# Five written orders in place of one estimated order, and a gated weighing in column halves

### Which lines change?

It has two parts.

**The order.** Each engine gets a list of its own, a hexadecimal number whose bits name the stream that goes next (`TURNS`). The lists differ. Steps are cut finer: an attention has 14 units, a round of the gated attention 5 steps, a tile 3, and the plan of a mixture and the answers 2. A few instructions move with that: a tail's logits come behind the first sequence's scores, `turn` and `tail turn` are two steps, GpSimd's scatters and roots go to other units. `choose_order` and its estimates are gone.

**Halves and quarters.** The gated `weigh` multiplies 64 queries at a time, so that the weights fill one half of the array's columns and the result lands in the lower or the upper 64 partitions. `by_token` gets `wide`: the gated router's first product goes in halves, the logits of all routers in quarters of 32 tokens.

```diff
-HEAD_START = 100.0
-LAST_WAIT = 32.0
+TURNS = {
+    "tensor": (
+        "1000000000000000000003344e64d56746f3a6b2c31d48ea9ca2593d2dac4c6a5ddfe6846359896384187443952a96589644"
...
+def follow(streams, engine, names):
+
+    for s in bin(int(TURNS[engine], 16))[3:]:
+        s = int(s)
         got = next(streams[s])
-        assert got == name, (s, got, name)
+        if engine == "tensor":
+            names[s].append(got)
+        else:
+            names[s].append(names[s].pop(0))
+            assert got == names[s][-1], (engine, s, got)
...
-                def by_token(k, what, weight, src, n, rows_=P):
+                def by_token(k, what, weight, src, n, rows_=P, wide=P):
                     ps = open_bank("g", *k, what)
                     for b in range(NB):
-                        mm = nc.tensor.matmul(ps[:, b * n:(b + 1) * n], src[0:rows_, seq(b)], weight,
-                                              start=True, stop=True)
+                        for at in range(0, P, wide):
+                            mm = nc.tensor.matmul(ps[at:at + wide, b * n:(b + 1) * n],
+                                                  src[0:rows_, b * P + at:b * P + at + wide], weight,
+                                                  start=True, stop=True)
...
                     scores(0, 0)
-                    yield "unit", 0.35 + more, 0.0
+                    yield "unit"
+                    scores(0, 2)
+                    yield "unit"
                     if tail is not None:
                         tail_logits(tail)
-                    scores(0, 2)
-                    yield "unit", 0.4 + more, 1.2
+                    yield "unit"
                     scores(1, 0)
-                    yield "unit", 0.45 + more, 0.4
+                    yield "unit"
+                    yield "unit"
                     scores(1, 2)
+                    yield "unit"
                     scores_t(0)
-                    yield "unit", 2.9 + 2 * more, 0.6
+                    yield "unit"
...
                                 j, i = c // 2, c % 2
-                                mm = nc.tensor.matmul(ps[:, c * (HE + 1):(c + 1) * (HE + 1)],
-                                                      ex[s][:, 2 * (p % 2) + i, 2 * b + j, :], ev[s][:, p % 2, b, i, :],
-                                                      start=True, stop=True)
+                                for part in range(2):
+                                    mm = nc.tensor.matmul(ps[head(part), c * (HE + 1):(c + 1) * (HE + 1)],
+                                                          ex[s][:, 2 * (p % 2) + i, 2 * b + j, head(part)],
+                                                          ev[s][:, p % 2, b, i, :], start=True, stop=True)
...
                         if n < HP:
                             scores(n)
+                        yield "gated unit"
                         if 3 <= n + 1 < HP:
                             keys(n + 1)
                         if 1 <= n <= HP:
                             scores_t(n - 1)
-                        yield "gated unit", 2.7 if 1 <= n < HP else 1.8 if n == HP else 0.5, 0.3
+                        yield "gated unit"
                         if 2 <= n + 1 < HP:
                             queries(n + 1)
+                        yield "gated unit"
                         if 2 <= n <= HP + 1:
                             weigh(n - 2)
+                        yield "gated unit"
...
                     maxima(0, 2)
+                    yield "unit"
                     if tail is not None:
                         gates_in(tail)
                     yield "unit"
...
                     tail_rows(t)
                     dve.wait_ge(sem[f"pos_ready{s}"], PAIRS * ("ABC".index(t[2]) + 1))
+                    yield "tail ranks"
                     make_plan()
+                    yield "plan"
                     find_answers()
                     tail_shares(t)
-                    yield "tail ranks"
-                    yield "plan"
+                    yield "answers"
...
-                        if next_norm and n == 2:
+                        if next_norm and n == 4:
                             root()
-                        if tail is not None and 4 <= n < 4 + 2 * NB:
-                            send(tail, n - 4)
+                        if tail is not None and 7 <= n < 7 + 2 * NB:
+                            send(tail, n - 7)
```

More of the change, by code:

```diff
@@ L344, in build @@
         block = ctx.enter_context(nc.Block())
-        order = []
+        names = [[] for s in range(STREAMS)]
         @block.tensor
@@ L409, in tail_logits @@
                     taken(*t, "tT")
-                    by_token(t, "logits", router[:, ROUTERS[tail_layer(t[2])], :], attT[s], NE)
+                    by_token(t, "logits", router[:, ROUTERS[tail_layer(t[2])], :], attT[s], NE, wide=32)
                 def ranks(t):
@@ L800, in stream @@
                 for i in range(PAIRS):
-                    yield "last", 0.0, 6.0
-            order.extend(choose_order([stream(s) for s in range(STREAMS)]))
+                    yield "last"
+            follow([stream(s) for s in range(STREAMS)], "tensor", names)
         @block.sync
@@ L899, in mixture @@
                     yield "plan"
+                    yield "answers"
                     for n in range(TILES + 2):
+                        yield "tile"
+                        yield "tile"
                         if n >= 2:
@@ L919, in stream @@
                         clear(1, i - 1)
-                    yield from idle("load", "kv", "turns")
+                    yield from idle("load", "kv", "turn", "tail turn")
                     yield from attention()
@@ L929, in stream @@
                     context((i + 1) % PAIRS, s, i, "L1")
-                    yield from idle("kv", "turns")
+                    yield from idle("kv", "tail turn", "turn")
                     yield from attention()
@@ L936, in stream @@
                 for i in range(PAIRS):
-                    yield from idle("turns", "q")
+                    yield from idle("turn", "tail turn", "q")
                     yield from units()
@@ L955, in stream @@
                     yield "last"
-            follow([stream(s) for s in range(STREAMS)], order)
+            follow([stream(s) for s in range(STREAMS)], "sync", names)
             for s in range(STREAMS):
@@ L1024, in end @@
                     yield "plan"
-                    for n in range(TILES + 2):
+                    yield "answers"
+                    for n in range(3 * (TILES + 2)):
                         yield "tile"
@@ L1038, in gated_attention @@
                     for n in range(HP + 3):
-                        yield "gated unit"
+                        for _ in range(3):
+                            yield "gated unit"
                         p = n - 2
@@ L1104, in stream @@
                     yield "last"
-            follow([stream(s) for s in range(STREAMS)], order)
+            follow([stream(s) for s in range(STREAMS)], "gpsimd", names)
         @block.scalar
@@ L1359, in stream @@
                     yield "last"
-            follow([stream(s) for s in range(STREAMS)], order)
+            follow([stream(s) for s in range(STREAMS)], "scalar", names)
         @block.vector
@@ L1908, in stream @@
                     yield "last"
-            follow([stream(s) for s in range(STREAMS)], order)
+            follow([stream(s) for s in range(STREAMS)], "vector", names)
     return {f"filled{i}": n for i, n in enumerate(banks.uses)}
```

215 lines of the change are left out of this document (141 added, 74 removed).

### What does the profiler show before the change?

The page is one execution under the profiler, slowest core; times in us unless marked ns, Lnnn a source line. Parts: engine busy times, 40 slices in busy tenths (PEclk is TensorE's granted clock), DMA queues, the critical chain, the costliest instruction groups (busy, mean ns, idle before and its releaser), DMA issues.

```text
span 3336.5 us, 69527 instructions
## 1 busy us (share of the span) xinstructions
PE 2727.8 (82%) x27122; PEld 1959.4 (59%) x27122; DVE 1986.4 (60%) x6643; ACT 1328.8 (40%) x3064; POOL 634.4 (19%) x847
## 2 busy tenths in 40 slices
PE   5777897866797987988998988988988998986963
PEld 2344676734575864764764764755755665655752
DVE  3556545467545356666666666766766766765542
ACT  2343343433484743334333334334334334334531
POOL 0122112233312011121121121121121111111043
PEclk7788898978898998998988998998999989998987
DMA  7300555500473700000000000000000000003454
GB/s 265 117 24 24 162 176 167 178 23 27 132 239 122 224 23 7 3 9 8 3 9 8 3 9 8 3 10 8 3 9 8 3 9 5 3 5 109 139 190 138
DMA packets 146676, 217.63 MB, mean 65 GB/s; under 512 B 20392, under 2 KB 99248, under 8 KB 146224
## 3 DMA queue, kind: packets, MB, share of 16 engines
q1 hardware_dynamic: 134064, 188.00, 18.0%
q0 software_dynamic: 12288, 25.19, 2.4%
HBM read 160.03 MB, written 53.08 MB: 64 GB/s over the span
## 4 chain that ended last, share of the span: by engine, by line
PE 56%; DVE 24%; ACT 10%; issue 4%; SPq 2%; POOL 2%; DMA 1%; POOLq 0%; DVEq 0%; ACTq 0%
PE bank L462 6%; DVE mx L1628 5%; PE bank L388 5%; ACT ex L1166 5%; PE bank L553 5%; PE bank L561 4%; PE bank L635 4%; PE bank L470 4%; PE bank L480 4%; PE bank L617 3%; PE bank L394 3%; PE bank L379 2%; PE bank L434 2%; PE bank L448 2%; PE bank L691 2%
## 5 line engine op out<-in xcount | busy, mean ns | idle before, releaser
L1166 ACT ACTIVATE ex<-bank 128x512 f32<-128x512 f32 x896 | 469.6, 600 | 628.1 <-PE bank L470 424.1
L1628 DVE TENSOR_REDUCE mx<-bank 128x4 bf16<-128x512 f32 x640 | 406.4, 683 | 123.7 <-PE bank L434 71.5
L978 POOL TENSOR_TENSOR rstd<-vare,power 128x2 f32<-128x2 f32 x192 | 136.5, 711 | 1303.0 <-DVE vare L1419 1303.0
L1045 POOL TENSOR_TENSOR oT<-oT 128x128 f32<-128x128 f32 x256 | 118.2, 462 | 907.9 <-DVE oT L1747 907.4
L448 PE MATMUL bank<-km,qb 32*128 32x512 bf16 x640 | 147.7, 459 | 169.8 <-DVE mx L1628 50.7
L462 PE MATMUL bank<-qm,kf 32*128 32x512 f32 x1280 | 223.6, 761 | 60.7 <-ACT ex L1166 37.7
L553 PE MATMUL bank<-qm,expert 128*128 128x128 f32 x1872 | 256.1, 280 | 17.9 <-DMA expert<-in_moe 14.0
L987 POOL DMA_INDIRECT sent<-tail_tok,pos x192 | 190.8, 994 | 374.1 <-DVE pos L1556 329.6
L388 PE MATMUL bank<-hT,wproj 128*128 128x256 f32 x736 | 242.3, 426 | 21.6 <-ACT hT L1125 10.7
L635 PEld LDWEIGHTS bank<-ev,ex 128*128 128x128 f32 x2048 | 248.0, 193 | 5.2 <-issue 0.2
L553 PEld LDWEIGHTS bank<-qm,expert 128*128 128x128 f32 x1872 | 233.2, 195 | 28.0 <-DMA expert<-in_moe 18.5
(11 more groups left out here) (206 smaller groups left out, 4867.1 us busy)
## 6 DMA issues: line engine op xcount, KB each, us to landing
expert<-in_moe SPq DMA_DIRECT2D x78, 578.0 KB, 4.8
expert<-in_moe SPq DMA_DIRECT2D x78, 512.0 KB, 4.5
expert<-in_moe SPq DMA_DIRECT2D x78, 384.0 KB, 3.9
sent<-zeros SPq DMA_DIRECT2D x8, 2560.0 KB, 13.1
ex<-sent SPq DMA_DIRECT2D x234, 64.0 KB, 3.7
answered<-qm SPq DMA_DIRECT2D x234, 64.0 KB, 3.9
ctxT<-ctx_kept SPq DMA_DIRECT2D x32, 128.0 KB, 2.0
wproj<-in_wproj SPq DMA_DIRECT2D x1, 3072.0 KB
```

The costliest lines, as they stand in the source:

```text
L1166: give(nc.scalar.activation(ex[s][:, i], ps[:].rearrange("p (i q) -> p i q", i=4), ACT.Exp, scale=SCALE), *key)
L1628: give(nc.vector.tensor_reduce(mx[s][:, b, HB * i:HB * i + HB], ps[:].rearrange("p (i k) -> p i k", i=HB), AX.X, ALU.max), *k, "s", b, i)
```

### What were the times without the change?

| | us |
|---|---|
| three runs | 3329.43, 3332.88 (median), 3336.05 |
| profiled execution | 3338.34 |
| its span | 3336.5 |
| TensorE, VectorE, ScalarE, GpSimd busy | 2727.8, 1986.4, 1328.8, 634.4 |
| mean granted clock of TensorE | 0.896 |

### Faster or slower?

Run time went down by 5.9%.

| | before | after |
|---|---|---|
| median of 8 runs of each, us | 3332.80 | 3137.22 (3132.46 to 3142.37) |
| ratio, 95% interval | 1 | 0.9413 (0.9402 to 0.9424) |
| span of the profiled execution, us | 3336.5 | 3135.3 |
| mean granted clock | 0.896 | 0.918 |

What follows compares the result with a forecast made beforehand. It took the long stretch as bound by TensorE, 12% lost to many short waits; -122 - 27 - 44 = -193 us from 3338.3 gives 3145, as a median 3140 us, own range 3060 to 3200.

Steps and rivals of the forecast that it cites:

- routers' parts: Router products in quarters and halves, 24 records (3 us) per period: taken at 0, with 10 us either way over all periods.
- order, long stretch: Third and fourth layer, 1846 us: TensorE filled to 94%, period 245.8 to 229.6 us, -122 us; bounds 0 and -158.
- halves of the weighing: Gated weighing by 64 queries: TensorE keeps 10.2 us per period, 5.8 of them counted, -44 us; bounds +13 and -77.
- TensorE busy over 92% of the long stretch: Sign that the order works in the third and fourth layer, beside a period of 215 to 230 us.
- The second reaches what the first has: Both streams in attention: second layer's TensorE share rises from 65% to the first layer's 76%, -27 us; bounds 0 and -92.
- the last 150 us stay: End of the kernel: stream 1 still has its last mixture to itself, so nothing changes there, 0 us.
- price of a weighing: Gated weighing: both column halves work side by side, 0.056 us per pair, 16 pairs 0.90 us instead of 1.73.
- Rival 1: Gated weighing: the halves load one after the other, 1.7 us as before, only the order counts; median 3197, chance 0.20.
- rival 4: Gated weighing: each half waits for its own load, 3.5 us instead of 1.73; median 3320, chance 0.04.
- Only 17.5 of the line's 30.4 us lie on the chain: Gated weighing, per period: only 57% of TensorE's saved time counts, so 10.2 us saved give 5.8.
- Rival 2: Whole kernel: the order leaves the waits as they were, only the weighing gains; median 3289, chance 0.14.
- Rival 3: Gated attention: both streams in it at once, TensorE filled to only 80%, slower; median 3390, chance 0.11.

### Why was the prediction right in the total, and where it was wrong?

The prediction had two mechanisms, less waiting by the order and a shorter weighing by the halves, and both are there. How much each is worth, and where, it mostly had wrong. The span, 3336.5 us before, goes to 3217.8 with the orders alone, 3153.9 with the halves, 3135.3 with the routers' parts. Set against the prediction's terms:

| term | forecast | measured |
|---|---|---|
| order, long stretch | -122 | -80.5 |
| order, everything before it | -27 | -60.2 |
| order, end | 0 | +22.0 |
| halves of the weighing | -44 | -63.9 |
| routers' parts | 0 | -18.6 |
| sum | -193 | -201.2 |

These are differences of single profiled executions. The halves' -63.9 has -5.9 in it from before the long stretch, where the two kernels do the same, so some 6 us is what such a term is uncertain by.

- **That the steps "let TensorE fill the long stretch as far as it is filled where one stream is in a mixture", 94%,** failed. The orders alone bring a period from 245.8 to 239.8 us, not to 229.6, and TensorE to 88.7%. 94% is reached only where both gated attentions coincide (95% of 84 us). In the other 150 us both streams wait on their own chains of queries, maxima, norms and routers, and the written orders did not fill them. "TensorE busy over 92% of the long stretch" was the sign set for it; it is 87.7%. The period was to be some 224 and is 228.8, still within the 215 to 230 that were its sign.
- **"The second reaches what the first has", -27**: the mechanism holds, the size was off. The second did reach it (75% against the 76% taken), which with its neighbours gave 35.8 us; that the first would gain nothing was wrong, as it gave 31.3. The mixture stages, full already, gave nothing (+1.0 and +1.6), as the argument from fullness has it.
- **That "the last 150 us stay"** failed for the gap between the last mixtures, which grew by 23 us; from the start of stream 1's last mixture to the end it holds (132.6 us, 130.6 before). The +22 of the table is work that the orders moved: when stream 0 begins its last mixture, stream 1 is further behind, so TensorE is busy for 217.6 us from there to the end instead of 195.3, and idle for 102.1 as before (102.4). The long stretch is rid of that work, so the two rows belong together: -58.5 where -122 was forecast. The first 150 did stay, to the busy time: 22.0 and 70.7 us of TensorE in the first 60 and the next 88 us, 22.5 and 70.8 before.
- **The halves, price of a weighing**: right. 0.058 us per pair was measured where 0.056 was taken, and 1.08 us to the next step with the changes of shape. Rival 1 (serial, 1.7) and rival 4 (over 3) are out. The rule behind rival 4 (the Trainium skill, TensorE: Matmul & The Clock Gate, Part 3, "The mechanism": loads overlap only where the row group differs) would make a record pair wait for its load; the trace disagrees, with two halves of the same rows in 0.058 us. The Trainium skill's other rule (TensorEngine Tiling, "Key Properties": tiles load and multiply in parallel) agrees with it.
- **"Only 17.5 of the line's 30.4 us lie on the chain", 57%,** failed as a step. The 10.2 us that TensorE keeps were worth 7.7 us per period under the new orders (239.8 to 232.1) and 0.1 under the old one (245.8 to 245.7). What a line's saving is worth hangs on the order that it runs under: alone, halves and orders give 11 and 112 us, together 175. The prediction added them as if apart.
- **The routers' parts at nothing, 10 us either way**: wrong, 18.6 us. Only the records were counted, and whole products lose clock too, as the lower grant in each of the three periods shows; how the rest divides stays open.
- **Rival 2** (the order does nothing) is out: 112 us. **Rival 3** (slower, both gated at once): they do coincide, and it is the best filled part of the period; VectorE has 73% there, not over 85%. The longest hole of the long stretch, 5.12 us up to 1976.13, is not its mechanism either: VectorE does two norms of one stream in it, one after the other. What the prediction didn't see is that 141 us hang on lists of their own; it held "no engine gets more work from it" and stopped at TensorE.

That the total came out is luck, as the errors cancel: 41 us too much in the long stretch and 22 not seen at the end stand against 33, 20 and 19 too little elsewhere.

### What carries over to other kernels?

Take a pipelined kernel's fullness from its own stages, and ask of each whether its work, and not the order, leaves the holes; a share reached beside a mixture says nothing of two attentions. Time saved on an engine that waits for others is worth as much as the order lets it be, so try an edit under the order that it will run with. Where several engines serve two streams, try a list for each before dividing steps further: here, fine steps under one estimated list were slower than coarse ones.

### What did the runs show that I had not expected?

- Sixteen records of 128x128 took 3.78 us instead of 2.05 behind a hole, and 8 products of no use in that hole brought them back to 2.05 and made the kernel 19 us faster. The same filling in the changed kernel made it slower by 20, together with more of it at a second place.
- Halves and quarters of the array's columns take the same time with 65 columns streaming (0.9413 and 0.9427): the load no longer shows.
- Taking 12 us of TensorE's work out of a period of the kernel before left the period at 245.7 us.
